# Reordering the Vector engine's round in a fused recurrence, state-space and expert kernel, and merging the slot arithmetic of the routing

## Chip, cores and metric

The kernel runs on one core of a Trainium2 chip. The metric is the device time of one launch in microseconds (us). The engines are called as in the profile: PE (TensorE, with PEld for its weight loads), DVE (VectorE), ACT (ScalarE), POOL (GpSimd) and SP (SyncE, which issues plain DMAs).

## What is computed

The input x has 8 sequences (batches) of 512 tokens with 128 features. Four stages follow one another; each adds to x.

```python
# 0a: gated recurrence on layernorm(x): three 128x128 gates, h[t] = f[t]*h[t-1] + i[t]*g(h_pre[t])
# 0b: an fp8-quantised 128x128 product of layernorm(x) with a bf16 bias; x = x + h + y
# 1a: on u = layernorm(x): in-projection, a causal convolution of 4 taps over 768 channels, silu,
#     a two-directional state-space scan (4 heads, chunks of 128 tokens, decay exp(segsum(dt*A))),
#     skip terms (x * D-like factor), gate silu(z), RMS norm, out-projection; x = x + result
# 1b: a mixture of 8 experts on layernorm'd tokens: gate logits, top 2, softmax of the two,
#     w2(silu(w1 x) * w3 x) per picked expert, weighted sum; x = x + result
```

## The kernel before

**Stages.** After a prologue the kernel runs nine rounds, `round_(n)` with n from 0 to 8, then a short tail `last()`, then `experts()` over 72 tiles of 128 routed rows, then `combine()`. Every engine has its own `round_(n)`, a hand-written order of calls; the engines meet only through semaphores. Each round works on three batches at once: batch n is in its scan (`units`: eight units u = 0 to 7, two directions by four chunks), batch n-1 is being gated and projected (`gate`), batch c = n+1 is in its convolution and routing (`conv`), and its stage 0 is also computed in the round (`l0`, with l = n+1, which counts batches from 0).

**A unit of the scan.** PE multiplies the decay's two sides (`mx_segments`, L541), ACT takes the exponential in place in one PSUM bank (`mx_decay`, L1535), DVE multiplies with the mask (`mx_decay`, L1002, the "decay product" of unit u), PE multiplies with the input (`mx_within`, L558). The carried part goes PE (`mx_unit`, L573 and L578), DVE (`mx_carried` L1012, `mx_state` L1020 and L1024, `mx_decayed` L981), PE (`mx_shift`, L586, which adds it to the bank `y_ps`). POOL scales the state in `mx_carried` (L1765), which `mx_state` of DVE waits for from unit 2 on.

**Closing a batch.** The last shift, `mx_shift(n-1, 7)`, stands on PE in the next round, behind the first product of the convolution and `l0_transpose`. DVE begins its round with `mx_gate(n-1)`: two additions of `y_ps` to `skip` (L1037) and two products with silu(z) (L1043). ACT squares them (L1539), PE sums them (`mx_squares`, L602, spread over `mx_conv(c, 1)`), and `mx_clear` (L536) frees `y_ps` for the next batch as soon as the additions are done. `mx_project` (L615) and `mx_finish` (L1055, four small operations) follow in the middle of the round.

**Convolution.** `mx_conv(c, j)` (L475) has eight products. Four take twelve passes of 512 columns each, the others three. Two blocks of channels are tapped on DVE (`mx_taps`, L972, six operations a round). `mx_gram` (L508) waits for ACT's silu of those (`mx_tapped`, L1513), DVE masks the result (`mx_mask`, L987), and the next round's first product (`mx_conv(c+1, 0)`) waits for the first mask, since both use bank 0.

**Input statistics.** `norm_stats(b, half)` on DVE (L846 to L854), `norm_rstd` on POOL (L1708 to L1713) and `norm_apply` on ACT (L1412) make one layernorm. Half 0 is that of x itself, half 1 that after stage 0. Half 0 of batch l+1 stands near the end of a round, on all three engines.

**Neighbours.** POOL adds the left and the right neighbour of every token (`mx_neighbours`, L1758), DVE multiplies and adds to `skip` (`mx_neighbours`, L1029).

**Routing.** `route_picks` on DVE (fourteen operations on 32 columns each) finds both picks; PE ranks the tokens (`route_ranks`); `route_slots` turns ranks into slot numbers. Every operation in them waits for the one ahead. POOL then writes 8 indirect DMAs (`scatter`, L1834) from `xr` to the slots, while `l0_round` (L1717, L1721, two operations of 512 columns), `mx_rms` (L1773), `l0_candidate` (L1727) and `mx_neighbours` stand ahead of them in POOL's queue. `route_slots` ends with two small operations on `xr` (L1224, L1225); `mx_skip` (L994) follows, and PE's `mx_conv(c, 2)` and `(c, 3)` wait for it.

```python
then(route, at, v.tensor_tensor(pos[:], l0b_ps[...], over_t(region[:], NT), ALU.add))      # L1218
for k in range(TOP):
    then(route, at, v.tensor_tensor(score[:], picks[k][:], pos[:], ALU.mult))              # L1221
    then(route, at, v.tensor_reduce(posf[:, k, :], score[:], AX.X, ALU.add))               # L1222
then(route, at, v.tensor_copy(slot[:], posf[:]))                                           # L1223
```

**Steps of dt.** `mx_dt` clamps (DVE L930), ACT applies softplus (L1469, L1471), `mx_rates` (L935, L940) makes the rates and `mx_inputs` (L962) the scaled inputs; `mx_conv(c, 4)` waits for two of these.

Of the kernel before, what the change touches and what calls it, by code (L numbers as in the profile page):

```python
# [32 lines left out]
REGION = B * S // P + 1  # L33
IDLE = E * REGION
# [21 lines left out]

IDENT, AFTER, BEFORE, UPTO, FROM, ONES, SELECT = range(7)
# [18 lines left out]
PICKED, RANKED, ROUTED = 14, 16, 23  # L76
# [12 lines left out]
def build(nc, x, w_gates, b_gates, w_fp8, s_in, s_w, b_fp8, w_inT, conv_w, conv_b, dt_bias, a_log, d_skip,  # L89
          w_fd, norm_w, w_outT, gate_w, w13, w2, consts, iotas, token_ids, spare_ids, slots_d, pairs_d, out):  # L90
    with ExitStack() as ctx:
# [118 lines left out]
        region = sb("region", [P, E])  # L210
        oh, score, pos = (sb(n, [P, NT, E]) for n in ("oh", "score", "pos"))
        both = sb("both", [P, NT, E], BF16)
        picks = [sb(f"picks{k}", [P, NT, E]) for k in range(TOP)]
# [169 lines left out]
        def _(pe):  # L383
# [256 lines left out]
            def round_(n):  # L640
# [8 lines left out]
                if gate:  # L649
                    mx_shift(n - 1, STEPS - 1)  # L650
# [88 lines left out]
                if conv:  # L739
                    mx_gram(c, 0)  # L740
                    mx_gram(c, 1)

# [96 lines left out]
        def _(v):  # L839
            def norm_stats(b, half):  # L840

                if half == 1:
                    v.wait_ge(x1_r, b + 1)
                if b + half > 0:
                    v.wait_ge(bag, 8 * b + 4 * half)
# [3 lines left out]
                if half == 1 or not (isinstance(b, int) and b == 0):  # L849
                    v.wait_ge(rs, 3 * (2 * b + half))  # L850
                v.wait_ge(bst, 8 * b + 4 * half + 4)
# [180 lines left out]
            def mx_gate(n):  # L1032
# [25 lines left out]
            def round_(n):  # L1058
# [80 lines left out]
                if conv:  # L1139
                    mx_taps(c, 0)  # L1140
# [23 lines left out]
                if l0:  # L1164
                    l0_rest(l)
                    mx_steps(l + 1)
# [7 lines left out]
            def last():  # L1174

                mx_gate(B)
# [15 lines left out]
            def route_picks(b):  # L1192
# [4 lines left out]
                for k in range(TOP):  # L1197
# [7 lines left out]
                    then(route, at, v.tensor_tensor(picks[k][:], over_t(rev[:], NT), over_e(low[:, k, :]), ALU.is_equal))  # L1205
                    if k == 0:

                        then(route, at, v.tensor_scalar(score[:], picks[0][:], -3.0e38, None, ALU.mult))
                        then(route, at, v.tensor_tensor(pos[:], score[:], logits[:, bass.ds(r0, NT), :], ALU.add))
                then(route, at, v.tensor_tensor(both[:], picks[0][:], picks[1][:], ALU.add))  # L1210
# [16 lines left out]
            def plan_padding():  # L1227
# [4 lines left out]
                then(plan, at, v.tensor_copy(count[:], l0b_ps[:, 0:E]))  # L1232
# [151 lines left out]
            v.wait_ge(const_r, 2)  # L1384
# [571 lines left out]
```

## Time and profile before

| what | us |
|---|---|
| median of 3 runs | 696.83 |
| lowest and highest run | 694.87, 698.52 |
| the profiled execution's own time | 696.67 |
| its span | 694.7 |
| DVE busy | 492.4 (71%) |
| PE busy | 554.0 (80%) |
| POOL busy | 335.3 (48%) |
| ACT busy | 349.9 (50%) |
| mean granted PE clock | 0.911 |

The span holds the work on the engines; about 2 us of the execution's own time lie around it. The rounds fill the stretch from 48 to 527 us, the experts that from 537 to 663 us, the weighted sums the rest.

### The profile page before, as it was taken

Reading aid. Unit: us, or ns where it says so; the run is one execution under the profiler, and the core shown is the slowest. Engines: PE = TensorE matmul, PEld = TensorE weight load, DVE = VectorE, ACT = ScalarE, POOL = GpSimd, SP = SyncE. Lnnn points to the kernel's source line nnn. Section 1 sums busy time; section 2 is a strip of 40 time slices with the busy share of each in tenths; the row PEclk is TensorE's granted clock in tenths of the full one; section 3 lists DMA queues with packets and bytes.
Section 4 is the critical chain, followed back from the end, with each engine's and each line's share of the span. In section 5 each row is a group of like instructions: output and inputs, shape, how many; then the busy total and the mean of one; then the engine's idle time right before and its main releaser. Section 6 shows DMA issues by size and latency. Waiting matters only on the chain.

```text
span 694.7 us, 11528 instructions
## 1 busy us (share of the span) xinstructions
PE 554.0 (80%) x3065; PEld 399.3 (57%) x3066; DVE 492.4 (71%) x1259; ACT 349.9 (50%) x679; POOL 335.3 (48%) x428
## 2 busy tenths in 40 slices
PE   3058677989889987997997998899597999999910
PEld 1035554766677666675675666667466566666600
DVE  3857768797897898789689788876963444444447
ACT  3626665576457457647645745634421555555400
POOL 4724724540951653284085155334620467766734
PEclk9559888899989999999999999999898999999965
DMA  6300000000000010000000001300110222222155
GB/s 201 81 0 1 31 1 0 32 2 0 17 17 1 0 33 1 1 31 1 1 14 20 1 1 51 162 10 24 32 32 1 64 76 78 77 74 76 50 186 178
DMA packets 33646, 28.84 MB, mean 42 GB/s; under 512 B 7855, under 2 KB 30769, under 8 KB 33344
## 3 DMA queue, kind: packets, MB, share of 16 engines
q1 hardware_dynamic: 28992, 19.20, 9.6%
q0 software_dynamic: 4608, 9.07, 4.0%
q8 instruction: 23, 0.38, 0.2%
q14 instruction: 23, 0.19, 0.1%
HBM read 17.03 MB, written 11.75 MB: 41 GB/s over the span
## 4 chain that ended last, share of the span: by engine, by line
PE 52%; DVE 30%; ACT 7%; issue 7%; POOL 1%; DMA 1%; DVEq 0%; POOLq 0%; ACTq 0%; SPq 0%
PE bank L475 16%; PE bank L776 9%; PE bank L793 5%; DVE front L972 4%; PE bank L404 3%; DVE x_all L1328 3%; PE bank L785 2%; DVE score L1221 2%; PE bank L558 2%; PE bank L602 2%; DVE mm_ L1002 2%; DVE st L848 2%; PE bank L586 1%; PE bank L764 1%; PE bank L578 1%
## 5 line engine op out<-in xcount | busy, mean ns | idle before, releaser
L475 PE MATMUL bank<-uT_hi,wc 128*128 128x512 f32 x256 | 88.6, 451 | 16.7 <-DVE w_in L994 7.9
L1847 POOL DMA_INDIRECT pairs<-zs,to_row x72 | 71.5, 993 | 28.5 <-issue 26.7
L1834 POOL DMA_INDIRECT slots<-xr,slot x64 | 67.4, 1054 | 17.4 <-issue 17.4
L1286 DVE TENSOR_TENSOR xqr<-magic,bank 128x256 f32<-128x256 f32 x72 | 30.3, 421 | 61.7 <-ACT magic L1642 60.7
L776 PE MATMUL bank<-work,xnT 128*128 x144 | 73.8, 594 | 0.0
L1717 POOL TENSOR_TENSOR xqr<-xqs,magic 128x512 f32<-128x512 f32 x8 | 10.2, 1273 | 124.4 <-DVE magic L874 124.4
L475 PEld LDWEIGHTS bank<-uT_hi,wc 128*128 128x128 f32 x256 | 49.5, 199 | 29.2 <-DVE w_in L994 8.5
L1535 ACT ACTIVATE bank<-bank 128x512 f32<-128x512 f32 x64 | 37.4, 584 | 43.4 <-PE bank L541 43.2
L1002 DVE SCALAR_TENSOR_TENSOR mm_<-bank,gm 128x512 f32<-128x512 f32 x64 | 43.9, 685 | 19.5 <-ACT bank L1535 19.3
L1642 ACT ACTIVATE magic<-bank 128x256 f32<-128x256 f32 x72 | 27.7, 384 | 56.5 <-PE bank L776 56.5
L573 PE MATMUL bank<-state,front 128*128 128x256 f32 x96 | 32.7, 425 | 17.4 <-DVE yo L1012 17.1
L793 PE MATMUL bank<-work,xqs 128*128 x288 | 44.7, 278 | 0.1
L1493 ACT ACTIVATE front<-bank,cb 128x512 f32<-128x512 f32 x16 | 11.0, 688 | 66.9 <-PE bank L475 66.9
L972 DVE SCALAR_TENSOR_TENSOR front<-praw,tapc,front 128x511 f32<-128x511 f32 (+2 forms) x48 | 43.3, 904 | 1.2
L558 PE MATMUL bank<-mm_,xdt 128*64 128x128 f32 (+1 forms) x512 | 43.7, 293 | 0.0
L558 PEld LDWEIGHTS bank<-mm_,xdt 128*64 128x64 f32 x512 | 27.6, 140 | 20.8 <-issue 20.8
L793 PEld LDWEIGHTS bank<-work,xqs 128*128 128x128 f32 x288 | 37.8, 191 | 1.3 <-issue 0.6
L1765 POOL TENSOR_TENSOR stt_<-state,ea 128x256 f32<-128x256 f32 x32 | 25.4, 793 | 23.7 <-DVE state L1020 19.4
L541 PE MATMUL bank<-right,left 128*128 128x512 f32 x64 | 36.6, 572 | 0.0
L475 PE MATMUL bank<-uT_lo,wc 128*128 128x512 f32 x128 | 36.3, 406 | 0.0
L1012 DVE TENSOR_TENSOR yo<-bank,ea 128x256 f32<-128x256 f32 x48 | 20.1, 418 | 20.7 <-PE bank L573 20.1
L586 PE MATMUL bank<-cst,yo 128*128 128x128 f32 (+1 forms) x192 | 34.5, 305 | 0.0
(244 smaller groups left out, 1492.3 us busy)
## 6 DMA issues: line engine op xcount, KB each, us to landing
xe<-slots SPq DMA_DIRECT2D x72, 66.0 KB, 1.8
x_all<-in_x SPq DMA_DIRECT2D x8, 256.0 KB, 5.3
work<-in_w SPq DMA_DIRECT2D x1, 2048.0 KB, 7.8
wc<-pairs SPq DMA_DIRECT2D x4, 512.0 KB, 5.5
out<-x_all SPq DMA_DIRECT2D x8, 256.0 KB, 2.6
pairs<-zs,to_row POOLq DMA_INDIRECT x72, 2.5
slots<-xr,slot POOLq DMA_INDIRECT x64, 2.3
work<-in_w SPq DMA_DIRECT2D x1, 1024.0 KB, 9.9
```

What stands on the lines that cost most here:

```text
L475: mm = nc.tensor.matmul(ps[:], one, u[:, first + k:first + k + S], start=(part == 0 and k == 0), stop=(part == 2 and k == len(w) - 1))
L541: nc.tensor.matmul(seg_ps[:], left[n % 2][:, u, :], right[n % 2][:].rearrange("p h l -> p (h l)"), start=True, stop=True).then_inc(seg_mm, 1)
L558: mm = nc.tensor.matmul(y_ps[ct][row:row + HDIM, first:last], xdt[n % 2][:, d, c, h * HDIM:(h + 1) * HDIM], mm_[:, u % 2, h, first - lo:la ...
L573: nc.tensor.matmul(carry_ps, cm[n % 2][:, d, c * P:(c + 1) * P], state[:, d, :], start=True, stop=True).then_inc(yo_mm, 1)
L586: mm = nc.tensor.matmul(y_ps[ct][:, first:last], yo[:, u % 2, ct * P:(ct + 1) * P], cst[:, IDENT, first - lo:last - lo], start=False, stop ...
L776: nc.tensor.matmul(bank[2 + n % 2][:], xeT[:, n % 2, :], ws1[:, bass.ds(e, 1), :].rearrange("p a f -> p (a f)"), start=True, stop=True).th ...
L793: mm = nc.tensor.matmul(bank[6 + n % 2][:, 0:D], hidT[:, n % 2, f * P:(f + 1) * P], ws2[:, bass.ds(e, 1), f, :].rearrange("p a d -> p (a d)"),
L972: v.scalar_tensor_tensor(rows[:, k:S], praw[:, q, 0:S - k], tapc[:, q, TAPS - 1 - k:TAPS - k], rows[:, k:S], ALU.mult, ALU.add).then_inc(t ...
L1002: v.scalar_tensor_tensor(mm_[:, u % 2, :, :], seg_ps[:].rearrange("p (h l) -> p h l", h=HEADS), 1.0, gm[:, d, c, :].unsqueeze(1).to_broadc ...
L1535: act(seg_ps[:], seg_ps[:], ACT.Exp).then_inc(dec_r, 1)
L1834: g.indirect_dma_start(slots_d, bass.IndirectOffsetOnAxis(ap=slot[:, k, j:j + 1], axis=0), xr[:, j, :], None).then_inc(scattered, 16)
L1847: g.indirect_dma_start(pairs_d, bass.IndirectOffsetOnAxis(ap=to_row[:, n, :], axis=0), ye[:, n, :], None, bounds_check=B * S * TOP - 1, oo ...
```

## The change

On DVE: half 0 of the input statistics moves from the end of the round to a place behind the clamps of stage 0, ahead of unit 1; the neighbours' terms move from the end of the round that convolves a batch to the next round, behind the picks; both blocks of taps now stand behind the seventh decay product (unit 7) instead of one before and one behind it; `mx_dt` moves ahead of unit 3's products, `mx_finish` and `mx_rates` ahead of `mx_carried(n, 3)`. The two additions of `mx_gate` become `mx_gate_sum`, which stands at the end of the round. On PE the last shift moves to the end of the round, behind `mx_gram`. ACT and POOL follow with their parts of the statistics (`norm_apply`, `norm_rstd`) and of dt; the order of the statistics is now the list `NORMS`. In the routing both picks lie in one tensor, and one product and one sum give both slots. The regions' offsets lie in `cum` from the start (the matmul over 128 partitions brings them in), less a centre which the last operation adds back.

The constants, and on PE:

```diff
+CENTRE = E * REGION // 2 - REGION // 2
+NORMS = [(0, 0), (0, 1), (1, 0)] + [one for b in range(1, B) for one in ((b + 1, 0), (b, 1)) if one[0] < B]
-PICKED, RANKED, ROUTED = 14, 16, 23
+PICKED, RANKED, ROUTED = 14, 16, 20
-        picks = [sb(f"picks{k}", [P, NT, E]) for k in range(TOP)]
+        picks = sb("picks", [P, TOP, NT, E])
+        both_at = sb("both_at", [P, TOP, NT, E])
...
                     l0_transpose(l)
-                if gate:
-                    mx_shift(n - 1, STEPS - 1)
...
                     mx_gram(c, 1)
+                if units and conv:
+                    mx_shift(n, STEPS - 1)
```

On DVE, first the gate, then `round_`:

```diff
-            def mx_gate(n):
+            def mx_gate_sum(n):
+                q = n % 2
                 v.wait_ge(nbs_r, 2 * n + 2)
                 v.wait_ge(sh_mm, 6 * n + 6)
                 for ct in range(CT):
                     v.tensor_tensor(skip[q][:, ct, :], skip[q][:, ct, :], y_ps[ct][:], ALU.add).then_inc(ya_r, 1)
+
+            def mx_gate(n):
+                q = n % 2
...
                     route_picks(c)
+                if units:
+                    mx_neighbours(n, 0)
+                    mx_neighbours(n, 1)
                 if l0:
                     l0_clamps(l)
+                if n < B - 2:
+                    norm_stats(l + 1, 0)
...
                     mx_decay(n, 2)
+                if conv:
+                    mx_dt(c)
...
                     l0_softplus(l)
-                if conv:
-                    mx_dt(c)
+                if gate:
+                    mx_finish(n - 1)
+                if conv:
+                    mx_rates(c)
                 if units:
                     mx_carried(n, 3)
...
-                    mx_rates(c)
                     mx_inputs(c, 0)
                     mx_inputs(c, 1)
-                if gate:
-                    mx_finish(n - 1)
...
                     norm_stats(l, 1)
-                if conv:
-                    mx_taps(c, 0)
...
                     mx_decay(n, 7)
                 if conv:
+                    mx_taps(c, 0)
                     mx_taps(c, 1)
-                if n < B - 2:
-                    norm_stats(l + 1, 0)
-                if conv:
-                    mx_neighbours(c, 0)
-                    mx_neighbours(c, 1)
...
                     l0_rest(l)
+                if units and conv:
+                    mx_gate_sum(n)
+                if l0:
                     mx_steps(l + 1)
```

In `route_slots`, and in the prologue, where `cum` gets its start:

```diff
-                then(route, at, v.tensor_tensor(pos[:], l0b_ps[:, 0:NT * E].rearrange("p (t e) -> p t e", e=E),
-                                                over_t(region[:], NT), ALU.add))
-                for k in range(TOP):
-                    then(route, at, v.tensor_tensor(score[:], picks[k][:], pos[:], ALU.mult))
-                    then(route, at, v.tensor_reduce(posf[:, k, :], score[:], AX.X, ALU.add))
-                then(route, at, v.tensor_copy(slot[:], posf[:]))
+                then(route, at, v.tensor_tensor(both_at[:], l0b_ps[:, 0:NT * E].rearrange("p (t e) -> p t e", e=E).unsqueeze(1)
+                                                .to_broadcast([P, TOP, NT, E]), picks[:], ALU.mult))
+                then(route, at, v.tensor_reduce(posf[:], both_at[:], AX.X, ALU.add))
+                then(route, at, v.tensor_scalar(slot[:], posf[:], float(CENTRE * P), None, ALU.add))
...
+            v.tensor_scalar(cum[:], iota[:, 0:E], float(REGION), float(-CENTRE), ALU.mult, ALU.add).then_inc(const_r, 1)
```

On ACT `norm_apply(l + 1, 0)` and `mx_dt(c)` stand between `l0_exp1(l)` and `mx_decay(n, 3)`, and on POOL `norm_rstd(l + 1, 0)` stands ahead of `l0_round(l)`. `plan_padding` subtracts the offsets (`centred`) from the totals. All else on these engines keeps its order.

## Rows read from the trace of the kernel before

**Rows 1.** The page: shares of the chain that ended last, by engine.
```profile
PE 52%; DVE 30%; ACT 7%; issue 7%; POOL 1%; DMA 1%; DVEq 0%; POOLq 0%; ACTq 0%; SPq 0%
```
**Rows 2.** Busy time by stretch, round 3: stretch, length, PE, PEld, DVE, ACT, POOL, clock, DMA.
```profile
276.20:334.50 58.30, 51.69 (x305) 38.08 (x303) 49.43 (x120) 34.94 (x58) 27.28 (x30) 0.97 0.03 10
```
**Rows 3.** Waits of PE in round 3: total us, times, longest us.
```profile
PE bank L475 <- DVE skip L994: 1.4, 1, 1.4
```
**Rows 4.** Timeline, beginning of round 3: start, duration, engine, line, [idle before it, releaser].
```profile
275.48 0.61 PE L586 MATMUL bank<-cst,yo 128*128 128x127 f32 x4
279.89 0.69 DVE L1002 SCALAR_TENSOR_TENSOR mm_<-bank,gm 128x512 f32<-128x512 f32 x1 [0.54 <-ACT bank L1535]
285.57 0.42 DVE L1020 COPY state<-bank 128x256 f32<-128x256 f32 x1 [0.91 <-PE bank L578]
287.75 0.69 DVE L1002 SCALAR_TENSOR_TENSOR mm_<-bank,gm 128x512 f32<-128x512 f32 x1 [1.43 <-ACT bank L1535]
```
**Rows 5.** Timeline, slot arithmetic of round 3 on DVE and POOL.
```profile
290.69 1.28 POOL L1717 TENSOR_TENSOR xqr<-xqs,magic 128x512 f32<-128x512 f32 x1 [19.14 <-DVE magic L874]
290.72 0.19 DVE L1218 TENSOR_TENSOR pos<-bank,region 128x32 f32<-128x32 f32 x1
290.95 1.07 DVE L1221 TENSOR_TENSOR score<-picks,pos 128x32 f32<-128x32 f32 x1
293.28 0.61 POOL L1765 TENSOR_TENSOR stt_<-state,ea 128x256 f32<-128x256 f32 x1
294.36 1.41 DVE L994 SCALAR_TENSOR_TENSOR skip<-bank,dcol,xs 128x512 f32<-128x512 f32 x2
```
**Rows 6.** Timeline, the same place of round 7, where POOL runs something else.
```profile
462.25 0.19 DVE L1222 TENSOR_REDUCE posf<-score 128x4 f32<-128x32 f32 x1
462.75 2.03 POOL L1758 TENSOR_TENSOR nb<-xs 128x512 f32<-128x512 f32 x2
462.92 0.90 DVE L1223 CAST slot<-posf 128x8 uint32<-128x8 f32 x1
463.85 0.96 DVE L1224 TENSOR_SCALAR xr<-xr 128x4 f32<-128x4 f32 x1
```
**Rows 7.** Timeline, middle of round 3.
```profile
302.22 0.42 DVE L1012 TENSOR_TENSOR yo<-bank,ea 128x256 f32<-128x256 f32 x1 [1.26 <-PE bank L573]
303.84 0.69 DVE L1002 SCALAR_TENSOR_TENSOR mm_<-bank,gm 128x512 f32<-128x512 f32 x1 [0.53 <-ACT bank L1535]
305.77 0.90 DVE L935 TENSOR_TENSOR dt<-dtr,dtc 128x32 f32<-128x32 f32 x1
309.37 1.11 DVE L1055 SCALAR_TENSOR_TENSOR x_all<-bank,rms,x_all 128x128 f32<-128x128 f32 x4
311.61 0.74 POOL L1765 TENSOR_TENSOR stt_<-state,ea 128x256 f32<-128x256 f32 x1
316.05 0.41 DVE L1024 TENSOR_TENSOR state<-stt_,bank 128x256 f32<-128x256 f32 x1
```
**Rows 8.** Timeline, end of round 3 and beginning of round 4.
```profile
325.90 0.29 DVE L848 BATCH_NORM_STATS2 st<-x_all 128x6 f32<-128x128 f32 x1
326.69 2.05 PE L508 MATMUL bank<-front 128*128 128x128 f32 x16 [0.57 <-ACT front L1513]
327.20 1.38 DVE L1029 SCALAR_TENSOR_TENSOR skip<-nb,dcol,skip 128x512 f32<-128x512 f32 x2
329.57 0.50 PE L475 MATMUL bank<-uT_hi,wc 128*128 128x512 f32 x1 [0.82 <-DVE gm L987]
334.49 1.28 DVE L1037 TENSOR_TENSOR w_in<-w_in,bank 128x512 f32<-128x512 f32 x2 [1.68 <-PE bank L586]
```
**Rows 9.** Timeline, end of round 7.
```profile
485.25 4.13 DVE L972 SCALAR_TENSOR_TENSOR front<-praw,tapc,front 128x511 f32<-128x511 f32 x3
493.71 1.19 PE L573 MATMUL bank<-state,front 128*128 128x256 f32 x2 [5.92 <-DVE yo L1012]
```
**Rows 10.** Timeline, PE at the lower granted clock, end of round 0.
```profile
95.34 0.77 PE L475 MATMUL bank<-uT_hi,wc 128*128 128x512 f32 x1
```

More of the change, by code:

```diff
@@ L840, in norm_stats @@
             def norm_stats(b, half):
+                at = NORMS.index((b, half))
                 if half == 1:
@@ L844, in norm_stats @@
                 if b + half > 0:
-                    v.wait_ge(bag, 8 * b + 4 * half)
+                    v.wait_ge(bag, 4 * at)
                     v.memset(carrier[:], 0.0)
@@ L848, in norm_stats @@
                     v.bn_stats(st[:, j, :], x_all[:, bass.ds(b * NT + j, 1), :]).then_inc(bst, 1)
-                if half == 1 or not (isinstance(b, int) and b == 0):
-                    v.wait_ge(rs, 3 * (2 * b + half))
-                v.wait_ge(bst, 8 * b + 4 * half + 4)
+                if b + half > 0:
+                    v.wait_ge(rs, 3 * at)
+                v.wait_ge(bst, 4 * at + 4)
                 v.memset(carrier[:], 0.0)
@@ L1204, in route_picks @@
                     then(route, at, v.tensor_reduce(low[:, k, :], score[:], AX.X, ALU.max))
-                    then(route, at, v.tensor_tensor(picks[k][:], over_t(rev[:], NT), over_e(low[:, k, :]), ALU.is_equal))
+                    then(route, at, v.tensor_tensor(picks[:, k, :, :], over_t(rev[:], NT), over_e(low[:, k, :]), ALU.is_equal))
                     if k == 0:
-                        then(route, at, v.tensor_scalar(score[:], picks[0][:], -3.0e38, None, ALU.mult))
+                        then(route, at, v.tensor_scalar(score[:], picks[:, 0, :, :], -3.0e38, None, ALU.mult))
                         then(route, at, v.tensor_tensor(pos[:], score[:], logits[:, bass.ds(r0, NT), :], ALU.add))
-                then(route, at, v.tensor_tensor(both[:], picks[0][:], picks[1][:], ALU.add))
+                then(route, at, v.tensor_tensor(both[:], picks[:, 0, :, :], picks[:, 1, :, :], ALU.add))
                 then(route, at, v.tensor_reduce(picked[:], both[:].rearrange("p t e -> p e t"), AX.X, ALU.add))
@@ L1231, in plan_padding @@
                 then(plan, at, v.tensor_tensor(weight[:, 1, :], best[:, 1, :], best[:, 0, :], ALU.subtract))
-                then(plan, at, v.tensor_copy(count[:], l0b_ps[:, 0:E]))
+                then(plan, at, v.tensor_tensor(count[:], l0b_ps[:, 0:E], centred[:], ALU.subtract))
                 then(plan, at, v.tensor_scalar(count_i[:], count[:], float(P - 1), None, ALU.add))
@@ L1383, in _ @@
             v.tensor_scalar(region[:], iota[:, 0:E], float(REGION * P), None, ALU.mult).then_inc(const_r, 1)
-            v.wait_ge(const_r, 2)
+            v.tensor_scalar(cum[:], iota[:, 0:E], float(REGION), float(-CENTRE), ALU.mult, ALU.add).then_inc(const_r, 1)
+            v.tensor_scalar(centred[:], iota[:, 0:E], float(REGION * P), float(-CENTRE * P), ALU.mult,
+                            ALU.add).then_inc(const_r, 1)
+            v.wait_ge(const_r, 4)
             v.wait_ge(prep_s, 7)
@@ L1402, in norm_apply @@
             def norm_apply(b, half):
-                s.wait_ge(rs, 3 * (2 * b + half + 1))
+                s.wait_ge(rs, 3 * (NORMS.index((b, half)) + 1))
                 if half == 1 and b > 0:
@@ L1567, in round_ @@
                     l0_exp1(l)
+                if n < B - 2:
+                    norm_apply(l + 1, 0)
+                if conv:
+                    mx_dt(c)
                 if units:
@@ L1619, in round_ @@
                 if n < B - 2:
-                    norm_apply(l + 1, 0)
                     l0_xnT(l + 1)
@@ L1703, in norm_rstd @@
             def norm_rstd(b, half):
-                at = 3 * (2 * b + half)
-                g.wait_ge(bag, 8 * b + 4 * half + 4)
-                if b + half > 0:
-                    g.wait_ge((xn_r, xn2_r)[1 - half], 4 * b + 4 * half)
+                at = NORMS.index((b, half))
+                g.wait_ge(bag, 4 * at + 4)
+                if at > 0:
+                    last_b, last_half = NORMS[at - 1]
+                    g.wait_ge((xn_r, xn2_r)[last_half], 4 * last_b + 4)
                 g.tensor_tensor(vpe[:], mv[:, :, 1], eps[:], ALU.add).then_inc(var_e, 1)
                 g.tensor_tensor(offset[:], mv[:, :, 0], minus[:], ALU.mult).then_inc(rs, 1)
-                g.wait_ge(var_e, 2 * b + half + 1)
+                g.wait_ge(var_e, at + 1)
                 g.tensor_tensor(rstd[:], vpe[:], half_neg[:], ALU.pow).then_inc(rs, 1)
-                g.wait_ge(rs, at + 2)
+                g.wait_ge(rs, 3 * at + 2)
                 g.tensor_tensor(offset[:], offset[:], rstd[:], ALU.mult).then_inc(rs, 1)
@@ L1778, in round_ @@
                 c, l = n + 1, n + 1
+                if n < B - 2:
+                    norm_rstd(l + 1, 0)
                 if l0:
@@ L1813, in round_ @@
                     scatter_padding()
-                if n < B - 2:
-                    norm_rstd(l + 1, 0)
             def last():
```

4 lines of the change are left out of this document (2 added, 2 removed).

## Prediction

> **What bounds the kernel now.** The chain that ended last gives PE about half of the span and DVE less than a third [rows 1]. This average hides two regimes, so I read one round by itself. In round 3 (58.3 us long, like rounds 2 to 5) DVE is busy for 49.4 us, PE for 51.7 with its loads beside it, and POOL for 27.3 [rows 2]. DVE has thus only some 9 us free, less than it seems, since each of its small operations also waits for the one ahead. In the timeline of the round the two engines take turns. Up to 302 us PE sets the pace and DVE waits: 0.54, 0.91 and 1.43 us ahead of unit 1 and the decay product of unit 2 [rows 4], 1.26 and 0.53 us around unit 3 [rows 7], and 1.68 us for the last shift at the beginning of the next round [rows 8]. From 304 us on DVE runs without a pause until the first mask, and the next round's first product waits for that mask [rows 8]. PE also waits for DVE at `mx_skip` [rows 3]. A change of DVE's order is therefore worth something if it carries work from the late part into the early waits. The experts, behind 537 us, are not touched.
>
> **The beginning of a round.** On PE the shift goes from its place behind the transposes: the work behind it started 0.44 us later than it would have (the shift started at 275.48, its four matmuls hold PE for that long) [rows 4]. ACT's copies stand between, so I take 0.26 us for the decay product of unit 1. The two additions of the gate (1.2 us) leave the beginning as well, but there DVE then waits for the chain PE, ACT's squares, ACT's exponential: in ACT's queue both squares still stand ahead of the exponential that the decay product at 279.89 waits for [rows 4]. So this part is worth 0.26, not 1.2.
>
> Then the neighbours' terms (two, 1.38 us busy, 1.3 on the chain) and the input statistics (1.3 us, 325.90 to 327.20) come in [rows 8], 2.6 us in all. From the decay product of unit 1 to that of unit 2 DVE took 7.86 us, of which 0.91 + 1.43 = 2.34 was waiting [rows 4]. With the additions it works 5.52 + 2.6 = 8.12 us, from a start 0.26 earlier: the decay product of unit 2 stands where it was, at 287.7. `mx_dt` behind it costs 0.2. Net: 0.2 us late. POOL's four operations of `norm_rstd` fall into its wait of 19.1 us for the quantiser [rows 5] and cost nothing unless they delay L1717 itself. ACT's `norm_apply` stands ahead of unit 3's exponential, whose product DVE reaches only behind `mx_skip` (294.36 [rows 5]): hidden, and worth 1.7 us at most if that cover goes.
>
> **The slots.** Now it takes 3.6 us from the rank read (290.72) to `mx_skip` (294.36) [rows 5]. Seven small operations at the step of 0.23 us between the first two would be 1.6. The rest is one thing: L1221, with two inputs in SBUF, took 1.07 instead of 0.19 us, as POOL's L1717 had begun at 290.69 and ran until 291.97 [rows 5]. L1218, with an input in PSUM, ran beside the same POOL operation in 0.19 us. The new product reads ranks from PSUM, so it will too (0.22 us, estimated from 0.19 for half the columns). With three operations for six and no such wait, 2.4 us would be gained (7 steps become 4, 0.7 us, and two waits of 0.87). But round 7 shows the next operations at such a place: the cast L1223 took 0.90 and the scalar addition L1224 0.96 us beside POOL's L1758, and the sum L1222 0.19 [rows 6]. POOL is still busy when the new slot operation comes, so it waits for L1717, L1224 for L1721, and L1225 for L1765, one after another, just as the two products and the cast did. `mx_skip` then starts as POOL's third operation ends (293.28 + 0.61 = 293.9): a gain of 0.4 [rows 5]. The bounds are 0.4 and 2.4; I take the low one, since rows 6 show these very operations. The Trainium skill (SBUF — State Buffer, Who interferes with whom) says that copy, cast and tensor_scalar can take the port pair that DVE shares with GpSimd, and that tensor_reduce cannot on trn2. By that rule, the trace agrees, only product and sum get free, and the gain is the low one; a reader who goes by L1221's row alone would book the high one. With the 0.2 us from above the net is 0.2 us early for `mx_skip`. PE waited 1.4 us there [rows 3]; 1.2 of them stay.
>
> **The middle.** `mx_finish` (L1055, 1.1 us) and `mx_rates` move into the wait of 1.26 ahead of unit 3's products; DVE then reaches them about when PE has them ready. ACT's part of dt is done long before, so its exponential of unit 4 comes sooner and the 0.53 us wait is nearly gone. L935 took 0.90 us where it stood, against a POOL operation, and should take 0.2. That makes 1.26 + 0.53 + 0.70 = 2.5 us by the time of unit 4 [rows 7], and everything behind it on DVE (recurrence, unit 5, prefix, residual, second statistics) moves by as much. There POOL is near. Its queue from L1717 to the last scaling of the state (311.61 + 0.74 = 312.35) does not get shorter; DVE's L1024 that needs it stood at 316.05 [rows 7] and now comes at 313.5. It fits, with 1.2 us left.
>
> **The end.** The order of taps and decay product 7 changes nothing for the sum, but PE gets unit 6 and 7 sooner. Neighbours and statistics (2.6 us) are gone between the taps and the mask, yet the mask needs `mx_gram`, which started 0.57 us late for ACT's silu [rows 8]. That silu stands behind ACT's copies, which follow the second statistics: it moves by 2.5 us and no more. So gram starts at 324.2 and ends at 326.25, the shift fills 0.45 us behind it, and the first product starts at 326.75 instead of 329.57 [rows 8]: 2.8 us. The additions of the gate take DVE 1.2 us beside PE's twelve passes, most of it where DVE waited for the logits.
>
> **Sum.** 2.8 us in each of rounds 1 to 6: 16.8. In round 0, which has no unit to wait for, the statistics (1.3) come ahead of the quantiser with nothing to hide them; with the slots' 0.4 taken off, 1.0 us lost. Round 7 has PE waiting 5.92 us for unit 6's carried part, because three taps and the planning of the experts stand ahead of it [rows 9]. The three taps took 4.13 us there beside POOL, against 0.7 each [rows 9]. They move behind (2.0 off), the planning inherits some of POOL's block (0.6 on), the neighbours leave (1.4 off), and the middle brings 1.5, as there is no lock on L935: 4.3 us. Round 8 and `last`: nothing; the additions there keep their place on the chain, and the neighbours fill a wait. 16.8 - 1.0 + 4.3 = 20.1. From the profiled execution's 696.67 us (span 694.7) that gives 676.5; this execution lies 0.2 below the median, so I set nothing against it.
>
> **Rivals.**
> 1. *The lock does not bite on the new slot operation*, because it is a scalar addition to unsigned integers and not a plain cast, or because POOL's order shifts. For: L1223 and L1224 took 0.2 us wherever POOL was still. Against: round 7. Then `mx_skip` starts 2 us earlier, PE gains at most its 1.4 us [rows 3], and POOL's queue caps the round at about 0.6 beyond mine: 0.6 x 7, 672 us. Chance 0.12.
> 2. *POOL or ACT becomes the bound.* The slack of 1.2 us at L1024 is small; if the late products delay the quantiser (L874, on which L1717 waits) by a microsecond more, or if POOL's operations get blocked by the softplus, state 5 waits. Or ACT's chain behind the second statistics holds gram. Half of the gain goes: 686 to 687 us. Chance 0.18.
> 3. *All waits close up*: the early part is not idle but just waits for a chain that moves with it, so that the 2.6 us come late at the slots and use up what the end returns: 2.8 - 2.4 = 0.4 us a round, with a little of round 7, 694 us. Chance 0.07.
> 4. *Slower, by PE's clock.* In round 3 the granted clock is 0.97 of 2.4 GHz [rows 2]; at the lower level of 1.2 GHz a pass of L475 shows 0.77 us [rows 10] and at the higher 0.50 [rows 8]: 0.27 more. A round has 60 such passes. The place is the beginning of a round, where PE now comes from a wait for ACT's silu and goes into twelve passes. It decides from 13 slow passes more in each of seven rounds (3.5 us each, 24 us), which brings 701. Against: PE's waits get shorter, not longer. Chance 0.05.
>
> **Numbers.** Forecast 676.5, chance 0.58 (its own range 672 to 682, from 2.2 to 3.4 us a round). Faster by over 0.5% (below 693.3) holds for it and rivals 1 and 2: 0.88. Within 0.5%, about what a measurement of this kernel can tell from no change: 0.07. Slower: 0.05. The range of 8 in 10 goes from 667, where the first product of a round also gains the rest of the PE wait at `mx_skip`, to 689, where rival 2 takes a little more than half.
>
> **What would show it.** Right: L1223's successor at about 0.8 to 0.9 us in rounds 1 to 6, not 0.2; L1224 at about 1 us; rounds of 55.5 us; DVE without a wait between units 1 and 2; a wait of DVE for gram of 1 to 2 us ahead of the first mask; PE's 5.92 us wait in round 7 gone. Wrong: slot operations at 0.2 us (rival 1), a wait of L1024 for POOL's L1765 (rival 2), L1717 later after the round's start than 19 us (rival 3), a granted clock under 0.9 in the rounds (rival 4).

## The result and the profile after

The changed kernel takes 669.6 us (median of 4 runs, 668.53 to 671.70) against 695.93 us of the kernel before on the same chip (4 runs): a ratio of 0.962, 95% interval 0.958 to 0.966. The profiled execution took 668.53 us with a span of 666.1; before it was a span of 694.7, so 28.6 us went. The forecast was 676.5 us in a range of 667 to 689, with 20.1 us gained. Direction and range held; the gain was put a quarter to a third too small.

The page of the changed kernel, the shares of the chain that ended last:

```profile
PE 40%; DVE 23%; POOL 17%; issue 12%; ACT 5%; DMA 1%; DVEq 0%; POOLq 0%; ACTq 0%; SPq 0%
```

PE and DVE have lost share and POOL has come in, from 1% [rows 1] to 17%. Two rounds side by side, each cut where DVE starts the product with silu(z) (stretch, length, PE, PEld, DVE, ACT, POOL busy, clock, DMA share, GB/s); first the changed kernel, a steady round (n = 5 in the code) and n = 7:

```profile
316.65:370.95 54.30, 50.54 (x302) 36.85 (x303) 48.32 (x117) 34.44 (x56) 27.71 (x30) 1.00 0.03 11
425.14:475.98 50.84, 45.29 (x270) 34.25 (x270) 39.61 (x102) 21.47 (x35) 25.93 (x27) 0.93 0.07 23
```

and the kernel before, cut the same way:

```profile
277.40:335.69 58.29, 51.67 (x303) 38.07 (x302) 49.42 (x121) 34.94 (x56) 27.28 (x30) 0.97 0.03 10
451.68:504.45 52.77, 44.26 (x264) 33.04 (x264) 42.16 (x106) 21.25 (x35) 26.11 (x27) 0.94 0.07 23
```

(The first of these is n = 4 in the code, the stretch of [rows 2]; the prediction calls it round 3, one too low, and nothing in it hangs on the name. The second is n = 7. The changed kernel's n = 4 is the odd one of its five, at 54.64 us; n = 5 of the kernel before took 58.32.) The first cut lies in round 2. From there five rounds took 58.73, 58.32, 58.29, 58.32 and 57.67 us; now they take 54.32, 54.28, 54.64, 54.30 and 54.19: 19.6 us. The first cut moved from 160.35 to 153.41 us, 6.9 us more, out of rounds 0 and 1 together. Round 7 gave 1.9, and the next 0.1. DVE lost 1.1 us of work in a round and 4.0 of time, so most of the gain is waiting. What DVE still waits for in the round from 312.9 to 367.2 us (total us, times, longest):

```profile
DVE mm_ L1008 <- ACT bank L1548: 2.9, 1, 2.9
DVE gm L993 <- PE bank L513: 0.9, 2, 0.5
DVE state L1030 <- POOL stt_ L1779: 0.5, 1, 0.5
DVE state L1026 <- PE bank L583: 0.2, 1, 0.2
```

Of the waits of [rows 4], the one before unit 1's state is down from 0.91 to 0.2 us and the one before decay product 2 is gone, and so are both of [rows 7]. One has grown: ahead of decay product 1, where DVE now has no gate additions to do, it stands still for 2.9 us. And there is a new one, for POOL. In the wait for gm there are two entries; the first, ahead of the first mask, is 0.3 us, where 1 to 2 were forecast. The slots in that round, on DVE and POOL (rows of PE and ACT left out):

```profile
332.73 1.27 POOL L1731 TENSOR_TENSOR xqr<-xqs,magic 128x512 f32<-128x512 f32 x1 [0.94 <-DVE magic L880]
332.76 0.23 DVE L1230 TENSOR_TENSOR both_at<-bank,picks 128x64 f32<-128x64 f32 x1
...
333.02 0.22 DVE L1232 TENSOR_REDUCE posf<-both_at 128x8 f32<-128x64 f32 x1
333.28 0.75 DVE L1233 TENSOR_SCALAR slot<-posf 128x8 uint32<-128x8 f32 x1
...
334.06 0.17 DVE L1234 TENSOR_SCALAR xr<-xr 128x4 f32<-128x4 f32 x1
334.08 1.29 POOL L1735 TENSOR_TENSOR xq<-xqr,magic 128x512 bf16<-128x512 f32 x1
...
334.27 1.12 DVE L1235 COPY xr<-low 128x4 f32<-128x4 f32 x1
...
335.43 1.41 DVE L1000 SCALAR_TENSOR_TENSOR w_in<-bank,dcol,xs 128x512 f32<-128x512 f32 x2
```

L1233 ends with POOL's L1731 and L1235 with L1735, but L1234 begins 0.02 us ahead of L1735 and takes 0.17. Two of the three small operations are held, not all three. `mx_skip` starts 0.97 us earlier, counted from the round's first product; 0.2 was predicted.

The end of the round, statistics and taps of the changed kernel:

```profile
359.12 0.20 POOL L1722 TENSOR_TENSOR vpe<-mv,eps 128x4 f32<-128x4 f32 x1 [0.92 <-DVE mv L860]
...
359.43 1.04 POOL L1725 TENSOR_TENSOR rstd<-vpe,half_neg 128x4 f32<-128x4 f32 x1
...
359.50 0.67 PE L578 MATMUL bank<-state,front 128*128 128x256 f32 x2
...
359.87 3.40 DVE L978 SCALAR_TENSOR_TENSOR front<-praw,tapc,front 128x511 f32<-128x511 f32 x3
...
362.60 0.63 PE L439 MATMUL bank<-cst,xr 128*128 128x128 f32 x4 [0.97 <-ACT xr L1425]
...
365.54 0.63 ACT L1526 ACTIVATE front<-front 128x512 f32<-128x512 f32 x1 [0.62 <-DVE front L978]
```

The long step of `norm_rstd`, its reciprocal root, has run for 0.44 of its 1.04 us when the taps begin, and PE has unit 6's carried part without a wait. The last row is the price: with all six taps in a row DVE finishes them later than ACT finishes the first silu, and the second silu waits 0.62 us for them. The experiment with the taps shows all three the other way round.

### The profile page after: what moved, and what is told of

Its sections match the earlier page's. It is cut to its first block, busy times and chain, and to the rows that moved or that the text cites. A ratio compares the mean times of both kernels' runs of the same rounds, so it can differ in the third digit from the quotient of the medians.

```text
span 666.1 us, 11484 instructions
## 1 busy us (share of the span) xinstructions
PE 549.2 (82%) x3050; PEld 391.8 (59%) x3066; DVE 479.0 (72%) x1237; ACT 347.5 (52%) x679; POOL 336.8 (51%) x427
## 4 chain that ended last, share of the span: by engine, by line
PE 40%; DVE 23%; POOL 17%; issue 12%; ACT 5%; DMA 1%; DVEq 0%; POOLq 0%; ACTq 0%; SPq 0%
PE bank L781 9%; PE bank L480 7%; POOL slots L1848 7%; PE bank L798 5%; DVE front L978 4%; DVE x_all L1338 3%; PE bank L790 2%; POOL nb L1772 2%; POOL stt_ L1779 2%; PE bank L409 2%; DVE st L854 2%; PE bank L513 2%; POOL rstd L1725 2%; DVE mm_ L1008 1%; PE bank L769 1%
## 5 line engine op out<-in xcount | busy, mean ns | idle before, releaser
L1848 POOL DMA_INDIRECT slots<-xr,slot x64 | 70.2, 1097 | 17.4 <-issue 17.4
L1722 POOL TENSOR_TENSOR vpe<-mv,eps 128x4 f32<-128x4 f32 x16 | 4.0, 249 | 132.1 <-DVE mv L860 132.0
L1008 DVE SCALAR_TENSOR_TENSOR mm_<-bank,gm 128x512 f32<-128x512 f32 x64 | 43.8, 684 | 20.3 <-ACT bank L1548 20.1
L578 PE MATMUL bank<-state,front 128*128 128x256 f32 x96 | 31.1, 406 | 6.6 <-DVE yo L1018 3.1
L1779 POOL TENSOR_TENSOR stt_<-state,ea 128x256 f32<-128x256 f32 x32 | 23.4, 731 | 19.3 <-DVE state L1026 14.7
L583 PE MATMUL bank<-xdd,btm 128*128 128x256 f32 x96 | 29.2, 386 | 1.9 <-issue 1.9
```

Of the source, the lines that this page charges most:

```text
L1008: v.scalar_tensor_tensor(mm_[:, u % 2, :, :], seg_ps[:].rearrange("p (h l) -> p h l", h=HEADS), 1.0, gm[:, d, c, :].unsqueeze(1).to_broadc ...
L1779: g.tensor_tensor(stt_[:, d, :].rearrange("p (h q) -> p h q", h=HEADS), state[:, d, :].rearrange("p (h q) -> p h q", h=HEADS), ea[n % 2][: ...
L1848: g.indirect_dma_start(slots_d, bass.IndirectOffsetOnAxis(ap=slot[:, k, j:j + 1], axis=0), xr[:, j, :], None).then_inc(scattered, 16)
```

## The experiments

Each kernel is compared with the kernel before on the same chip (698 to 700 us there, 695.93 for the first row of the changed kernel). One table for all, in us; the last four columns are of the profiled execution, cut as above: the first cut, the sum of the five rounds behind it, round 7, and round 8 with its granted clock.

| kernel | median | ratio (95%) | first cut | five rounds | round 7 | round 8 |
|---|---|---|---|---|---|---|
| before | 695.93 | 1 | 160.35 | 291.3 | 52.8 | 23.2 (0.93) |
| changed | 669.60 | 0.962 (0.958, 0.966) | 153.41 | 271.7 | 50.8 | 23.1 (0.93) |
| `e12_again`: changed, again | 668.98 | 0.958 (0.956, 0.961) | 154.04 | 272.0 | 50.8 | 23.1 (0.93) |
| `e2_taps` | 676.65 | 0.968 (0.963, 0.973) | 152.15 | 278.3 | 52.8 | 23.1 (0.93) |
| `e7_middle` | 675.76 | 0.968 (0.964, 0.974) | 153.37 | 277.6 | 50.7 | 25.5 (0.80) |
| `e3_pool` | 666.35 | 0.954 (0.949, 0.960) | 154.01 | 268.7 | 50.7 | 23.1 (0.93) |
| `e1_slots` | 678.65 | 0.973 (0.968, 0.978) | 162.37 | 271.8 | 50.7 | 23.3 (0.93) |
| `e4_stats` | 667.55 | 0.955 (0.951, 0.960) | 152.53 | 272.2 | 50.7 | 25.2 (0.80) |
| `e8_neigh` | 668.06 | 0.958 (0.952, 0.964) | 150.28 | 272.5 | 52.0 | 25.0 (0.81) |
| `e6_shift` | 669.17 | 0.962 (0.955, 0.974) | 152.43 | 269.8 | 50.3 | 25.7 (0.80) |
| `e9_early` | 658.84 | 0.944 (0.939, 0.948) | 150.15 | 262.8 | 50.7 | 25.6 (0.80) |
| `e10_both` | 661.43 | 0.948 (0.945, 0.950) | 153.52 | 262.1 | 50.4 | 26.1 (0.80) |
| `e13_slots_alone` | 690.82 | 0.988 (0.985, 0.991) | 156.53 | 288.6 | 52.3 | 25.7 (0.80) |
| `e14_taps_alone` | 703.37 | 1.008 (1.005, 1.011) | 160.25 | 295.0 | 51.5 | 26.3 (0.77) |

The last column is to be read first. Round 8's work is the same in nearly all of them, yet it takes 23.1 to 23.3 us at a clock of 0.93 and 25.0 to 26.3 at 0.77 to 0.81. So up to 3 us of any difference between two medians may be this column, and the sums of the rounds tell more than the totals. They are read from one execution each; the two of the changed kernel differ by 0.6 us in the first cut and by 0.2 in the five rounds.

> The changed kernel once more, beside the others on one chip: 669 to 671, ratio 0.958 to 0.966.

**The taps.** One call goes back ahead of unit 6:

```diff
                     norm_stats(l, 1)
+                if conv:
+                    mx_taps(c, 0)
...
-                    mx_taps(c, 0)
                     mx_taps(c, 1)
```

> The changed kernel with the first three taps back ahead of the carried part of unit 6. Theory A (as predicted: the order of taps and decay product 7 is worth nothing in rounds 1 to 6, but some 4 us in round 7): 672 to 674. Theory B (the taps, with two SBUF inputs, block POOL's norm_rstd, on which ACT's copies and through them the last silu and mx_gram wait; this is the 1.2 us a round that the prediction missed): norm_rstd takes 2.5 us again instead of 1.6, 0.9 to 1.2 us in each of rounds 1 to 6 plus round 7, 678 to 681.

The five rounds took 56.20, 54.87, 56.20, 56.20 and 54.78 us, and round 7 52.75. The same place of its fourth round (timeline, DVE and POOL and one row of PE):

```profile
361.72 2.29 DVE L978 SCALAR_TENSOR_TENSOR front<-praw,tapc,front 128x511 f32<-128x511 f32 x3
361.88 0.61 POOL L1723 TENSOR_TENSOR vpe<-mv,eps 128x4 f32<-128x4 f32 x1 [0.92 <-DVE mv L860]
...
362.61 1.52 POOL L1726 TENSOR_TENSOR rstd<-vpe,half_neg 128x4 f32<-128x4 f32 x1
...
364.50 0.77 PE L578 MATMUL bank<-state,front 128*128 128x256 f32 x1 [2.26 <-DVE yo L1018]
```

The taps read two inputs in SBUF, as POOL's small operations do, and POOL's four take 2.5 us from L1723's start to the end of the last instead of 1.6. The two rounds at a full clock (54.87 and 54.78) are 0.6 us longer than the same two of the changed kernel. Two things move in them at once, and this run doesn't part them: ACT has the layernorm 0.9 us later, and PE starts unit 6's carried part 2.2 us later. In the round from 208.35 us on:

```profile
253.38 1.65 ACT L1426 ACTIVATE xr<-x_all,offset,rstd 128x128 f32<-128x128 f32 x4 [0.75 <-POOL offset L1728]
...
255.21 0.60 PE L439 MATMUL bank<-cst,xr 128*128 128x128 f32 x4
```

ACT waits for POOL and ends at 255.03; PE takes up the transposes of its result 0.18 us later, but straight behind other work and without a wait, where in the changed kernel it stood idle for 0.97 us ahead of them. So with a fast `norm_rstd` PE's late unit 6 might have held the chain at nearly the same place. Either way it is the order of the taps.

The rest is the clock. PE waits 2.26 us for unit 6, and in the 6 us behind this wait (same columns as above) the granted clock is

```profile
364.50:370.50 6.00, 5.50 (x31) 4.59 (x32) 3.71 (x5) 4.82 (x11) 1.33 (x1) 0.73 0.00 0
308.62:314.62 6.00, 6.00 (x34) 4.79 (x35) 3.72 (x5) 5.27 (x11) 1.34 (x1) 0.72 0.00 0
253.43:259.43 6.00, 5.43 (x43) 4.52 (x44) 4.35 (x6) 5.97 (x12) 1.34 (x1) 1.00 0.01 3
```

0.73 and 0.72 in the first two, a part of it at the lower of the two levels (1.2 GHz); both rounds took 56.20. The same wait left the clock at 1.00 in the third, and that round took 54.87. The whole round's clock is 0.97 in each of the three long ones and 1.00 in both short ones. The changed kernel, with no such wait, has 1.00 in all five. (The kernel before has the same wait and clocks of 0.94 to 1.00, yet n = 3, 4 and 5 took 58.3 us all the same: there DVE had no pause up to the mask.) So the order of the taps is worth 0.6 us a round plus 1.0 to 1.3 where the clock drops, and 1.9 in round 7: 8.4 us behind the first cut, which itself came 1.3 us earlier; the medians differ by 7.0. The theory "worth nothing" has fallen; theory B has its 2.5 us in `norm_rstd`, but its 678 to 681 us are not reached. The Trainium skill (SBUF — State Buffer, Who interferes with whom) says that a DVE instruction with two inputs in SBUF contends with a GpSimd instruction that reads SBUF, and the trace agrees: 1.04 against 1.52 us for the same operation.

**Taps alone, on the kernel before.** `mx_taps(c, 0)` behind decay product 7, nothing else.

> The kernel before with the first three taps moved behind the decay product of unit 7, and nothing else. Theory A (as predicted: nothing in rounds 1 to 6, 2 us or more in round 7): ratio 0.996 to 0.998, the rounds stay at 58.3 us. Theory B (norm_rstd of the second statistics is free of the taps, 1.6 instead of 2.5 us, and ACT's chain to mx_gram starts earlier): but here the masks also wait behind the statistics and the neighbours on DVE, 2.6 us, so that the rounds change by less than 0.3 us as well; norm_rstd shows 1.6 us all the same, and the gain of 0.9 needs both parts.

Slower by 0.8%, or 4.9 us; 3 of them may be round 8's clock, and rounds 2 to 7 together are 2.4 us longer. No theory had that. In the round from 279.13 to 338.14 `norm_rstd` was free of the taps as in the changed kernel, yet the mask came 10.69 us behind the start of the second statistics, before 10.38, since DVE still had all six taps, the statistics and the neighbours to do: with DVE's own queue the last thing ahead of the mask, POOL's gain is nothing. And PE waited 1.5 to 1.7 us in these rounds for the mask, about twice as long as before (0.82 [rows 8]). In two rounds of five the clock fell right behind this wait, in PE's twelve passes:

```profile
390.61 0.49 PE L475 MATMUL bank<-uT_hi,wc 128*128 128x512 f32 x1 [1.72 <-DVE gm L987]
...
392.48 2.05 PE L475 MATMUL bank<-uT_hi,wc 128*128 128x512 f32 x4
```

Four passes take 2.05 us, where the same four took 1.17 in the round before; such a round lasts 60.2 us, the two in between 58.7 and 59.0. That is the mechanism and the place of rival 4, brought out by this one move without the others, at 1.5 us in two rounds and not at 3.5 in seven. Behind the waits of 1.69 and 1.70 us of two other rounds the clock did not fall.

**The middle.** `mx_finish` and `mx_rates` back where they were; `mx_dt` stays early:

```diff
-                if gate:
-                    mx_finish(n - 1)
-                if conv:
-                    mx_rates(c)
...
                 if conv:
+                    mx_rates(c)
                     mx_inputs(c, 0)
                     mx_inputs(c, 1)
+                if gate:
+                    mx_finish(n - 1)
```

> The changed kernel with mx_finish behind the scaled inputs and mx_rates behind unit 3 again (mx_dt stays early). Theory A (as predicted, the middle is the largest part: both fill a wait of DVE early and cost their time late, and mx_rates meets POOL there): unit 4's products come 1.7 us later, unit 5's state 1.2 (the 0.5 us of slack behind POOL goes first): 7 to 10 us in all, 676 to 679. Theory B (POOL's queue binds unit 5 so firmly that DVE's order ahead of it does not matter): 669 to 671.

The rounds took 55.27 and 55.28 us at a clock of 1.00, 55.6 to 55.8 in the three at 0.97. The move is worth 1.0 us a round, up to 1.4 with the clock; 675.8 lies just under theory A's range.

**POOL's queue.** Unit 5's scaling of the state ahead of the second four scatters:

```diff
+                    mx_carried(n, 5)
                 if conv:
                     scatter(c, 1)
-                    mx_carried(n, 5)
```

> The changed kernel with one change on POOL: the scaling of the state for unit 5 goes ahead of the second four indirect DMAs. Theory B (POOL's queue binds unit 5): DVE's wait of 0.5 us for it goes, 0.5 us in each of rounds 1 to 6, 3 us, about 667. Theory A (POOL is only touched, DVE's chain is the bound): no change, 669 to 670.

The rounds took 53.64 to 54.03 us, 0.6 less each, and DVE has no wait for POOL. In the changed kernel DVE waits for POOL here once a round, 0.48 or 0.49 us in all five:

```profile
352.85 1.61 POOL L1848 DMA_INDIRECT slots<-xr,slot  x1 [0.30 <-issue]
...
354.48 0.62 POOL L1779 TENSOR_TENSOR stt_<-state,ea 128x256 f32<-128x256 f32 x1
...
355.24 0.42 DVE L1030 TENSOR_TENSOR state<-stt_,bank 128x256 f32<-128x256 f32 x1 [0.49 <-POOL stt_ L1779]
```

From its first quantiser operation (L1731, 332.73 us) over the neighbours' sums and eight scatters to the end of this L1779 POOL never pauses for longer than 0.31 us. Rival 2's mechanism is there, at 0.6 us a round, not at the 1.4 that it was priced at.

**The slots.** The six operations of before in the changed kernel (and zeros in `cum` and `centred`):

```diff
-                then(route, at, v.tensor_tensor(both_at[:], ...
-                then(route, at, v.tensor_reduce(posf[:], both_at[:], AX.X, ALU.add))
-                then(route, at, v.tensor_scalar(slot[:], posf[:], float(CENTRE * P), None, ALU.add))
+                then(route, at, v.tensor_tensor(pos[:], ...
+                for k in range(TOP):
+                    then(route, at, v.tensor_tensor(score[:], picks[:, k, :, :], pos[:], ALU.mult))
+                    then(route, at, v.tensor_reduce(posf[:, k, :], score[:], AX.X, ALU.add))
+                then(route, at, v.tensor_copy(slot[:], posf[:]))
```

> The changed kernel with the six old operations of the slot arithmetic (two products on two SBUF inputs) in place of the three new ones; nothing else undone. Theory A (every microsecond that DVE reaches mx_skip earlier is passed on): mx_skip comes about 1.0 us later in each of rounds 1 to 6, so 6 to 7 us, about 676. Theory B (from L1717 to unit 5's state POOL's queue binds the round, and that queue starts at the quantiser, ahead of the slots): DVE has slack up to unit 5, the wait of DVE for POOL's L1779 shrinks or goes, and at most 2 us are lost, 669 to 672.

9 us lost, more than theory A's 6 to 7, and none of them in the five rounds (54.32, 54.31, 54.32, 54.30, 54.56). There `mx_skip` starts 0.94 us later behind the cut (19.72 against 18.78), the carried part of unit 5 0.59 later, and state 5 at 38.60 against 38.59: what the slots lose, the wait for POOL gives back. All 9.0 us lie ahead of the first cut. Round 0 of this kernel:

```profile
61.34 1.25 DVE L1233 TENSOR_TENSOR score<-picks,pos 128x32 f32<-128x32 f32 x1
...
62.85 1.10 DVE L1233 TENSOR_TENSOR score<-picks,pos 128x32 f32<-128x32 f32 x1
...
64.41 1.13 DVE L1236 TENSOR_SCALAR xr<-xr 128x4 f32<-128x4 f32 x1
65.57 0.96 DVE L1237 COPY xr<-low 128x4 f32<-128x4 f32 x1
...
67.38 3.78 PE L480 MATMUL bank<-uT_hi,wc 128*128 128x512 f32 x8 [3.76 <-DVE skip L1000]
```

and of the changed kernel:

```profile
64.50 2.13 PE L480 MATMUL bank<-uT_hi,wc 128*128 128x512 f32 x8 [1.14 <-DVE skip L1000]
```

Four operations are held by POOL there, and the skip term comes 2.9 us later. PE waits 3.8 us instead of 1.1, and the next eight passes take 3.78 us, not 2.13; the granted clock of the 16 us from the start of these passes is 0.71, against 0.82. The delay is 2.9 us at this skip and 8.2 at that of round 1 (124.53 against 116.31 us).

> The kernel before with the new slot arithmetic alone. Theory F (as predicted: the slot operation, L1224 and L1225 wait for POOL one after another, mx_skip starts 0.4 us earlier): 0.4 us in each of rounds 0 to 6, 3 us, ratio 0.995. Theory G (as the profile of the changed kernel shows, the first scalar addition slips in between two operations of POOL, and mx_skip starts 1.0 us earlier; DVE is free of POOL's bound in this kernel, so that it is passed on): 1.0 us in each of rounds 1 to 6 and more in rounds 0 and 1, where PE's wait for mx_skip brings its clock down: 6 to 12 us, ratio 0.983 to 0.991.

This is the new slot arithmetic alone on the kernel before (the same diff the other way). Its first cut comes 3.8 us earlier, and the five rounds are 2.7 us shorter together. Slot, addend and copy took 0.76, 0.17 and 1.12 us there, the same pattern as above. So the part is worth 1.2% alone, and where it is worth something depends on what else bounds the rounds. Theory G's 1.0 us a round is there at `mx_skip` (22.15 us behind the first product, before 23.12), but only 0.5 of it reaches the end of the round; the granted clock of four of the five rounds is 0.91, where the kernel before had 0.94 to 1.00.

**The other moves, one at a time.** The input statistics back at the end of the round, on DVE, ACT and POOL:

```diff
-                if n < B - 2:
-                    norm_stats(l + 1, 0)
...
                     mx_taps(c, 1)
+                if n < B - 2:
+                    norm_stats(l + 1, 0)
```

> The changed kernel with half 0 of the input statistics back at the end of the round, on DVE, POOL and ACT. Theory A (early it fills a wait, late it costs its 1.3 us on DVE): up to 1.3 us in each of rounds 1 to 5, 5 to 7 us, about 675, less 1 in round 0. Theory C (late it stands in DVE's wait for mx_gram, 0.3 to 0.6 us each, and early it pushes the quantiser, with which POOL's bound queue begins): the early place costs as much as it saves, 668 to 671.

The rounds are 0.1 us longer each, the first cut comes 0.9 us earlier. The neighbours' terms back behind the taps (`mx_neighbours(c, 0)` and `(c, 1)` there):

> The changed kernel with both neighbours' terms back behind the taps of their own round. Theory A (1.3 us on DVE's path there, less the 0.3 us that the first mask waits for mx_gram): 0.3 to 1.0 us in each of rounds 1 to 7, 671 to 676. Theory C (early they only fill, late they only fill): 669 to 670; the quantiser then starts no earlier, since the decay product of unit 2 waits for ACT.

The rounds are 0.15 us longer each, round 7 1.1 longer, the first cut 3.1 earlier. The last shift on PE and the gate's additions back at the beginning:

> The changed kernel with the last shift and the two additions of the gate back at the beginning of the next round. Theory A (as predicted: the shift costs 0.26 us there, the additions nothing): 0.3 to 0.5 us in each of rounds 2 to 7, 671 to 673. Theory D (the shift only moves 0.44 us of PE from behind mx_gram, where the next product waits for it, to behind the transposes: what the beginning loses the end gains): 669 to 670, with the rounds at 54.3 us.

The rounds are 0.3 to 0.7 us shorter (53.99, 53.99, 54.30, 53.98, 53.52), the first cut comes 1.0 earlier, and round 8's clock takes 2.6 back. In the total none of the three moves can be told from nothing; in rounds 0 to 6 the neighbours undone are 2.4 us faster and the shift with the additions 2.9; the statistics' 0.4 lies within the 0.8 by which the two executions of the changed kernel differ there. With the taps and the middle moved, DVE reaches the mask in time even with the statistics or the neighbours (1.3 us each) back at the end; `e14_taps_alone` has both there, and is late. Both at once in the changed kernel wasn't tried. Nor was the early `mx_dt` undone by itself: the six kernels with one part undone are 11.7 us longer in the five rounds, all told, of the 19.6 gained, and the rest is not split.

**A version that uses what is left.** DVE stands idle for 2.9 us ahead of decay product 1, with the picks right behind it, and POOL's chain to state 5 starts at the quantiser. So the picks go ahead of the decay product and the quantiser ahead of unit 1's state:

```diff
-                    mx_decay(n, 1)
...
                     route_picks(c)
...
+                    mx_decay(n, 1)
...
+                if l0:
+                    l0_quantise(l)
                 if units:
                     mx_state(n, 1)
...
-                if l0:
-                    l0_quantise(l)
```

> The changed kernel with two more moves on DVE: route_picks ahead of the decay product of unit 1 (into a wait of 2.9 us), and the quantiser ahead of unit 1's state. Theory B (POOL's queue, which begins with the quantised input, binds the round up to unit 5): L1717's counterpart starts 3 us earlier in the round, DVE's wait for the state of unit 5 goes, and the slots meet POOL's later operations; 0.6 to 1.2 us a round, 661 to 666. Theory A (DVE's own work is the bound): the same, since the free 2.9 us are filled. Theory E (the part up to mx_conv(c, 3) is bound by PE and ACT): less than 0.3 us a round, 668 to 670.

The best of all: rounds of 52.38, 52.39, 53.06, 52.41 and 52.56 us, and a first cut 3.3 us earlier. DVE's waits from 304 to 357 us:

```profile
DVE gm L993 <- PE bank L513: 1.4, 3, 0.6
DVE yo L1018 <- PE bank L578: 0.9, 1, 0.9
DVE mm_ L1008 <- ACT bank L1548: 0.7, 1, 0.7
DVE state L1026 <- PE bank L583: 0.2, 1, 0.2
```

2.9 have become 0.7, and the wait for POOL is gone; how much each of the two moves brings isn't shown. Its slot operation and addend take 0.17 us each, since POOL's two quantiser operations are over before the ranks come; only the copy is still held (1.27 us, beside L1741). Beside POOL's L1787, an operation on 4 columns, they are not.

> The changed kernel with route_picks ahead of unit 1's decay product and the quantiser ahead of unit 1's state (rounds at 52.4 us), and the last shift and the gate's additions back at the beginning of the next round (rounds at 54.0 instead of 54.3 by themselves). If the two add up: rounds at 52.1 us, 656 to 659. If the additions now stand in DVE's way, since no wait of 2.9 us is left behind them: rounds at 52.8 to 53.4, 661 to 664.

This has the shift and the additions at the beginning on top of that. The gains don't add up: the rounds are as long (52.04 to 52.75), and the first cut comes 3.4 us later.

## Why the prediction was right, and where it was not

- **The beginning of a round** held: decay product 2 stands 16.43 us behind the first product, before 16.51, with the statistics and neighbours in front of it. `norm_rstd` on POOL and `norm_apply` on ACT cost nothing there.
- **The slots**: the lock was right (L1233 at 0.75, L1235 at 1.12 us), rival 1 with 0.2 us for both is out. "L1224 waits for L1721" missed: it slipped in between two POOL operations, which gives 0.97 us for 0.2 at the skip. In the steady rounds this changes little. In rounds 0 and 1 the prediction took the slots for 0.4 us; they were worth 9.0 there in the changed kernel, and 3.8 alone in the kernel before.
- **The middle**: 2.5 us by unit 4; measured 3.05 at unit 4's carried part (36.12 against 39.17 us behind the first product), 2.85 at state 5, where POOL holds it. Of the 3.05, `e7_middle` takes 0.9 back and `e1_slots` 0.4. The rate operation L935 is down from 0.90 to 0.17 us, as forecast. "It fits, with 1.2 us left" missed by 1.7: state 5 waits 0.49 us. DVE came 3.3 us sooner instead of 2.5, and POOL's queue, which was to stay as long as it was, got 0.7 us longer: its first quantiser operation stands 19.45 us behind the first product in both kernels, the end of its last scaling at 41.82, before 41.11.
- **The end** is the step that failed: "the order of taps and decay product 7 changes nothing for the sum". It was costed by DVE's work alone; `e2_taps` shows it to be worth 0.6 us a round, 1.6 to 1.9 where the clock falls. In the changed kernel the reciprocal root in `norm_rstd` is no longer held by the taps, so ACT has the layernorm 3.16 us after the statistics begin, not 4.02, and PE has unit 6 without a wait. Some 0.3 of the 0.9 us is lost again where the second silu waits for the six taps. ACT's silu was to move "by 2.5 us and no more", since the chain was followed from DVE to ACT past POOL's part in it. The 1.2 us by which a round beat the sum (4.0 against 2.8) are then 0.6 for the order of the taps, 0.3 for the middle (2.84 at the second statistics for 2.5) and 0.3 between the start of `mx_gram` and the first product (2.25 us in `e2_taps` with the old order, where 2.55 were forecast).
- **Rounds 0 and 1**: predicted 1.0 lost and 2.8 gained, measured 6.9 gained, by the slots. The statistics cost 0.9 us there (1.3 predicted), the neighbours 3.1 (nothing predicted).
- **Round 7**: 4.3 predicted, 1.9 measured. PE's wait of 5.92 [rows 9] is 3.1 now, not gone; and DVE waits 1.9 us for PE's totals (0.6 before). Undoing the taps takes 1.9 back, undoing the neighbours 1.1, undoing the middle nothing (50.7); that the two make more than the whole gain isn't explained.
- **The shift and the gate's additions at the end** were to gain 0.26 us and cost nothing; together they cost 0.3 to 0.7 us a round (`e6_shift`, which doesn't part them).

By the cuts the sum of 20.1 was 5.6 us short for the five rounds, 5.1 short for rounds 0 and 1, and 2.4 over for round 7.

What stays open: why the granted clock falls behind a wait of 2.26 us in three rounds of `e2_taps` and not in two, and behind one of 1.7 us in two rounds of `e14_taps_alone` and not in two others; whether `norm_rstd` or PE's late unit 6 sets the 0.6 us; and what sets the clock of round 8, which wasn't tried. That the clock makes 9.0 us of a 2.9 us delay in round 0 was read from the passes, and not separated from the other waits in the way.

## What to carry to other kernels

Cost a move on one engine by what runs beside it on the others, too: here moving three operations back by 0.9 us sped up four tiny ones on POOL that the next engines wait for. A step that is hidden in the steady rounds can be worth most in the first ones, where nothing covers it; read those by themselves. And when a large wait has gone, look at the new wait list before all else: 2.9 us in front of one operation showed where the next 10 us were to be had.

## What the runs showed of the hardware

- Operations of 4 to 8 elements a partition, with one input in SBUF, took 0.17 us in the clear and 0.75 to 1.27 us beside a POOL operation of 512 columns, whose end is their end. Starting 0.02 us ahead of it was enough to be free of it, and a POOL operation of 4 columns beside them did not hold them (0.17 us in `e9_early`).
- It works the other way too: POOL's reciprocal root on 128x4 took 1.04 us in the clear and 1.52 beside a DVE tap of 511 columns, its addition on 128x4 0.20 and 0.61.
- A PE wait of 2.26 us in an otherwise full round was followed, three times of five, by some 5 us in which the granted clock was partly at the lower level (0.72 or 0.73 over 6 us), and one of 3.8 us in round 0 by eight passes in 3.78 us instead of 2.13. There the wait cost more than its length.
